# Eight products of constants in front of TensorE's wait for the low part of s

### What is the reference?

```python
def layer(x, ctx, mask, ...):
    x = x + xattn(layernorm(x), ctx, ctx, mask, Wq, Wk, Wv, Wo)   # softmax(q k^T / sqrt(32)) v, then Wo
    x = x + ffn(layernorm(x), ...)
    return x

def ffn(x, Win, bin_, W1, b1, W2, b2, Wout, bout):
    s = einsum('btd,dm->btm', x, Win) + bin_          # 64 numbers a row
    h = relu(s[..., None] * W1 + b1)                  # 64 x 16
    g = einsum('btmh,mh->btm', h, W2) + b2
    return einsum('btm,md->btd', g, Wout) + bout
```

### What was edited?

Before the wait for the low part of s, and behind the wait for the free bank (which now comes first), TensorE writes eight products of 128 x 128 by 512 columns into the bank of `ffn_pre` 0. Their operands are constants, the spread matrix and a piece of the transposed Wq. The product of `ffn_pre` 0 starts the bank anew, so nothing reads their result.

```diff
+IDLE = 8
...
             def ffn_pre(step, j):
+                tr.wait_free(pe, step, "pre", j)
                 if j == 0:
+                    for _ in range(IDLE):
+                        pe.matmul(tr.bank(step, "pre", j), spread[:, j, :], wqT[:, 0, 0, :], start=True, stop=True)
                     mm.wait_read(pe, step, "s", 0)
-                tr.wait_free(pe, step, "pre", j)
                 pe.matmul(tr.bank(step, "pre", j), spread[:, j, :], s_parts[:, :], start=True, stop=True)\
                     .then_inc(tr_ready, 1)
```

### What did one profiled run look like?

One profiled execution on the slowest core, in us unless ns is written; L12 is line 12 of the kernel. 1 busy time (PEld: TensorE's weight loads), 2 busy tenths in 40 slices (PEclk: granted clock), 3 DMA queues, 4 the chain that ended last, 5 costly groups with the idle time before them and its releaser, 6 DMA issues.

```text
span 878.5 us, 17231 instructions
## 1 busy us (share of the span) xinstructions
PE 752.8 (86%) x6482; PEld 352.6 (40%) x6482; DVE 625.4 (71%) x1134; ACT 515.9 (59%) x833; POOL 619.6 (71%) x627
## 2 busy tenths in 40 slices
PE   6777759898989898999989898989898998979455
PEld 4433425353534444443435353534344443424121
DVE  2236468787878787887878787878888787787322
ACT  2425434848384766757474948385765758473513
POOL 6115396969697886979796969697796979595720
PEclk9889969899999999999989999989999998999877
DMA  8523454594849595777668584959486866565511
GB/s 331 149 53 80 87 119 86 113 203 108 205 81 210 109 190 111 179 147 169 132 134 193 114 187 103 218 91 202 99 184 143 183 119 120 85 132 85 132 49 72
DMA packets 329676, 120.95 MB, mean 138 GB/s; under 512 B 317295, under 2 KB 317959, under 8 KB 329595
## 3 DMA queue, kind: packets, MB, share of 16 engines
q1 hardware_dynamic: 329019, 119.22, 62.9%
q10 hardware_dynamic: 576, 0.64, 0.2%
HBM read 22.77 MB, written 16.78 MB: 45 GB/s over the span
## 4 chain that ended last, share of the span: by engine, by line
PE 48%; DVE 13%; ACT 12%; POOL 11%; issue 8%; DMA 6%; SPq 1%; POOLq 0%; ACTq 0%; DVEq 0%
PE mm_banks L1626 11%; PE tr_banks L1626 11%; PE mm_banks L1730 5%; PE mm_banks L1684 5%; PE lg_banks L1665 4%; ACT inner L985 3%; PE mm_banks L1740 3%; DMA xT<-x_parts 3%; PE lg_banks L1658 3%; POOL xr L713 2%; POOL h_space L703 2%; ACT x_normed L916 2%; PE tr_banks L1721 2%; DVE stats L1348 2%; DVE xr L1345 2%
## 5 line engine op out<-in xcount | busy, mean ns | idle before, releaser
L1626 PE MATMUL tr_banks<-xT,wqT 128*128 128x512 f16 x768 | 182.7, 390 | 11.9 <-DMA xT<-x_parts 9.3
L736 POOL TENSOR_TENSOR p_parts<-probs,p_parts 128x616 f16<-128x616 f32 x128 | 171.9, 1357 | 26.0 <-ACT p_parts L965 25.8
L1626 PE MATMUL mm_banks<-woT,aT 128*128 128x512 f16 x768 | 171.1, 379 | 6.7 <-issue 4.5
L730 POOL TENSOR_TENSOR probs<-probs,row_inv 128x616 f32<-128x616 f32 x128 | 154.6, 1217 | 5.0
L957 ACT ACTIVATE probs<-probs 128x616 f32<-128x616 f32 x128 | 91.1, 712 | 64.2 <-DVE probs L1316 63.7
L1316 DVE TENSOR_TENSOR probs<-lg_banks,row_max 128x616 f32<-128x616 f32 x128 | 102.4, 800 | 34.7 <-POOL p_parts L736 24.5
L1312 DVE TENSOR_REDUCE row_max<-lg_banks 128x8 f32<-128x616 f32 x128 | 99.8, 779 | 29.0 <-PE lg_banks L1665 29.0
L1626 PEld LDWEIGHTS tr_banks<-xT,wqT 128*128 128x128 f16 x768 | 74.0, 100 | 114.5 <-issue 35.2
L937 ACT ACTIVATE h_space<-xr,shift,rstd 128x512 f32<-128x512 f32 x64 | 48.9, 805 | 115.8 <-POOL shift L693 115.8
L1326 DVE TENSOR_REDUCE row_sum<-probs 128x8 f32<-128x616 f32 x128 | 98.1, 786 | 21.1 <-ACT probs L957 19.6
L1626 PEld LDWEIGHTS mm_banks<-woT,aT 128*128 128x128 f16 x768 | 72.9, 98 | 99.8 <-issue 14.6
(11 more groups left out here) (92 smaller groups left out, 977.8 us busy)
## 6 DMA issues: line engine op xcount, KB each, us to landing
xr<-in_x SPq DMA_DIRECT2D x32, 512.0 KB, 5.1
out_x<-xr SPq DMA_DIRECT2D x32, 512.0 KB, 3.1
v_now<-v_blocks SPq DMA_DIRECT2D x6, 384.0 KB, 5.4
pT<-p_parts SPq DMA_TRANSPOSE x128, 3.7
k_blocks<-kT_all SPq DMA_DIRECT2D x64, 19.2 KB, 3.0
pT<-in_L_xattn_Wk SPq DMA_DIRECT2D x1, 1024.0 KB, 9.0
wq_raw<-in_L_xattn_Wq SPq DMA_DIRECT2D x1, 1024.0 KB, 12.9
qT<-in_L_xattn_Wv SPq DMA_DIRECT2D x1, 1024.0 KB, 15.0
```

The lines of the kernel that those rows point to most:

```text
L730: pool.tensor_tensor(block_of(k), block_of(k), inv, ALU.mult).then_inc(probs_ready, 1)
L736: pool.tensor_tensor(p_parts[:, k % PS, 1, 0:2 * LW], probs[:, k % 4, :], p_parts[:, k % PS, 0, 0:2 * LW], ALU.subtract).then_inc(p_lowere ...
L1626: last = pe.matmul(bank, stationary(a, c), moving(b, c), start=(n == 0), stop=(n == len(passes) - 1))
```

### How long did it take before?

| what | value |
|---|---|
| time, median of 3 (lowest to highest) | 879.2 us (878.3 to 879.46) |
| the profiled execution's own time, and its span | 880.34 us, 878.5 us |
| TensorE busy | 752.8 us (86%) |
| VectorE, GpSimd, ScalarE busy | 625.4, 619.6, 515.9 us |
| granted TensorE clock, mean over the span | 0.931 |
| TensorE idle before line 1721, ended by VectorE's line 1370 | 44.0 us in 16 waits |
| spread products (line 1721), 128 of them: min, median, max | 379, 390, 634 ns |

### What was predicted before the run?

VectorE sets the wait itself, so only the slow TensorE clock behind it could be saved: fourteen drops at 0.9 us make 13 us, two thirds counted, 879.2 - 9 = 870 us, range 862 to 881.

### Faster or slower?

About level: a run takes 0.45% less time than it did.

The changed kernel takes 874.4 us, the median of five runs (873.64 to 875.32), against 878.71 us for the kernel before in the same comparison (five runs, 874.28 to 879.46). The ratio is 0.9955, with a 95% interval of 0.9936 to 0.9973: 4.3 us faster, where 9 us was forecast. The profiled execution took 873.64 us with a span of 871.9 us.

The account below looks back on a forecast made before the run.

Parts of the forecast that it names:

- a third taken off: Of 13 us for fourteen drops, two thirds (9 us) counted: later VectorE and GpSimd waits and the drain take some.
- The products fit: In TensorE's wait for the low part of s: eight products take 1.72 us of 1.93 us, ending just before it.
- The clock: Behind the wait for s: low after 14 of 16 waits, back after 5 to 6 us; products should keep it up.
- The price of a fall: First spread product to end of second g block: 10.85 us undisturbed, 11.79 us slow, so about 0.9 us a drop.
- a step at full clock waits for ScalarE instead: Behind the wait for s: why a drop costs about 0.9 us, not the 2.5 us from the products alone.
- the drain has other rests that lower the clock: In the drain: other rests lower the clock, one reason to count 9 us instead of 13 us.

### Why the clock stayed up and the gain was half of the forecast

The forecast was 9 us: a fall of TensorE's clock behind each of fourteen waits, priced at 0.9 us, with a third taken off. The measured gain is 4.3 us (interval 2.4 to 5.6), and it does not come from where it was forecast. In the thirteen looped steps the kept clock is worth nothing that can be measured. They took 612.59, 612.85 and 613.55 us in three traces with the products there, against 611.07 to 614.16 us in five traces without them, 612.59 us on average. With the products in the looped steps alone the time was 0.9984 of that of the kernel before, without any products (only the order of the waits changed) 0.9983.

The part that the products are shown to bring comes from the last three steps. With the products there alone the kernel took 874.88 us, 0.9956 of the kernel before, as the changed kernel with 0.9955: 0.27% less than without any products, about 2.4 us (the intervals of these two ratios overlap a little, 0.9938 to 0.9975 and 0.9968 to 0.9999). In the traces these steps and the end took 101.73 to 102.29 us in four with the products there (mean 102.03), and 102.35 to 104.53 us in four without them (mean 103.50), about 1.5 us.

Where the other 2 to 3 us come from is open. The order of the two waits went with 1.5 us when it was changed alone. The lead-up, from the start of the program to the first spread product, took 160.16 us in one trace of the kernel before and 157.50 us in another, and 157.47 and 157.62 us in the two of the changed kernel. When the kernel before had the short form it took 874.53 us, 0.5 us more than the changed kernel in the same comparison (874.03 us). But the kernel with products in the last steps alone had the long form in its trace (159.78 us) and still took 874.92 us, so the lead-up does not explain the rest by itself. Why the changed kernel was in the short form each time it was traced is open too; its five timed runs lie within 1.7 us, those of the kernel before spread over 5.2 us.

**The products fit.** The prediction counted 1.72 us for eight products in 1.93 us of waiting. They took 1.90 us from the first start to the last end, the first product that is needed came 2.83 us after the input projection as before. Right.

**The clock.** It was to stay up. In the 5 us behind the wait it was below 0.95 in twelve of thirteen looped steps before and in none after. Right. But the prediction has it come back after 5 to 6 us, and in nine of the twelve the mean over the first 5 us is 0.66 to 0.69: it was at 1.2 GHz for a part of them only.

**The price of a fall was the step that failed.** "So a drop costs about 0.9 us" was read from two steps of one trace: 10.85 us from the first spread product to the end of the second g block (the products that read the last ReLUs) in the undisturbed sixth one, 11.79 us in the slow seventh one. These are different steps. The seventh takes 11.32 us in the changed kernel, at a clock of 1.00 throughout, so half of the difference is not the clock's. The other half, 0.47 us, is, and ScalarE waited 0.35 us for TensorE in it; but this was one of only three looped steps in which the clock stayed at 0.50 for the whole 5 us. When the seventh step had a mean of 0.66, in another trace of the kernel before, it took 11.32 us as well. Of the eleven slow ones among the first twelve steps of the kernel before, five took 10.86 to 10.94 us, no longer than the undisturbed one. Over these twelve steps the stretch averages 11.29 and 11.18 us in two traces of the kernel before, 11.08 and 11.14 us in two of the changed kernel: about 0.1 us a step in place of 0.9 us.

ScalarE sets this stretch: the ReLUs that read the spread products start 2.36, 3.07 and 1.93 us apart in a slow step that cost nothing and 2.36, 3.06 and 1.93 us apart in a fast one. What TensorE loses at 1.2 GHz it takes out of its own waits for ScalarE in the first g block (1.65 us long in that slow step, 2.31 us in the fast one). The prediction named this ("a step at full clock waits for ScalarE instead") and still left 0.9 us of the loss on the path. The test that shows the slack: 2.15 us of extra products per step in this place, at the full clock, cost 0.61 us a step in the traces, so that about seven tenths were absorbed.

**A faster ScalarE alone did not let the clock pay.** With half of the ReLU work left out the looped steps took 607.88 us without the products and 608.10 us with them, one trace each. In a typical step TensorE came 0.57 us earlier out of this stretch, and in the seventh step it then waited 0.47 us longer for data of GpSimd (0.82 us, without the products 0.35 us). Behind ScalarE the next engine stands close; what the clock would be worth with both shortened was not tried.

**The last steps** were counted as a loss ("the drain has other rests that lower the clock"), and there the products do gain. In the last step no softmax is left, and ScalarE waits for TensorE: 5.04 us in the rows before, 3.45 us in those after. ScalarE in the last step of the kernel before, with its idle time in brackets:

```profile
860.67 0.78 ACT L985 ACTIVATE inner<-tr_banks,inner_cols,w_div 128x512 f32<-128x512 f32 x1 [2.21 <-PE tr_banks L1721]
861.95 2.26 ACT L985 ACTIVATE inner<-tr_banks,inner_cols,w_div 128x512 f32<-128x512 f32 x3 [0.50 <-PE tr_banks L1721]
866.54 2.79 ACT L985 ACTIVATE inner<-tr_banks,inner_cols,w_div 128x512 f32<-128x512 f32 x4 [2.33 <-PE tr_banks L1721]
```

and in the changed kernel:

```profile
855.07 2.79 ACT L986 ACTIVATE inner<-tr_banks,inner_cols,w_div 128x512 f32<-128x512 f32 x4 [1.99 <-PE tr_banks L1724]
859.31 2.79 ACT L986 ACTIVATE inner<-tr_banks,inner_cols,w_div 128x512 f32<-128x512 f32 x4 [1.46 <-PE tr_banks L1724]
```

TensorE in the 5 us from the first spread product of that step, in the kernel before:

```profile
860.02:865.02 5.00, 4.55 (x13) 0.50 0.26 105
```

and in the changed kernel:

```profile
854.64:859.64 5.00, 4.35 (x16) 1.00 0.26 105
```

From the first spread product to the end of the second g block this step took 10.40 and 9.42 us in two traces of the kernel before, at granted clocks of 0.50 and 0.66 in the first 5 us, and 8.55 us in both of the changed kernel, at 1.00. So here every step of the clock shows in the time. The part of it that reaches the end is smaller: the whole last step took 18.48 and 17.51 us before, 17.26 and 17.17 us after.

**The order of the two waits**, which the change also turns round, went with 0.17% less time when it was changed alone (interval 0.01 to 0.32%). That is 1.5 us, less than the 2.66 us between the two forms of the lead-up, and it can't be told from them.

The Trainium skill, on the page "TensorE: Matmul & The Clock Gate", section "HAM oscillation — how this bites in real kernels", counts the penalty of a slow clock as the throttled time by one minus the ratio of the clocks. An estimate by that page: a mean granted clock of 0.931 over 878.5 us means 121 us at half speed, one of 0.966 over 871.9 us 59 us, and half of the difference would be 31 us of gain. The trace does not agree: the kernel gained 4.3 us, since most of the time that TensorE got back was time in which it would have waited for another engine.

### What carries over to other kernels?

Work that keeps TensorE's clock up in a wait pays only where TensorE sets the pace behind the wait: look first whether the engine that reads its results stands idle there until TensorE delivers. Price an event that comes in many steps by all of them, and compare a step with the same step of another trace, not with its neighbour; the steps without any fall of the clock (10.86 to 11.86 us here) spread as widely as the effect read from the pair. And before a difference of half a per cent is explained, cut both traces into stretches: here the largest piece of the 6.6 us between the first two traces lay ahead of the change, and a second trace of the kernel before was as short there.

### What did the runs show of the hardware that was not expected?

The fall of the clock is not fixed by the length of the wait: idle waits of 2.72 to 2.84 us brought it down in twelve of thirteen looped steps of the kernel before and left it at 1.00 in one of 2.84 us. With eight products in the wait, and so idle pieces of at most 0.9 us, it never fell in the 5 us behind the waits of the looped steps in any of the four kernels that had them there.

The same 32 products of the setup, the K projection, took 10.85 us in one execution of the kernel before and 8.53 us in another. These products in 4 us of the first trace and of the second (from:to, length, busy, products, granted clock, DMA share, GB/s):

```profile
15.00:19.00 4.00, 4.00 (x8) 1.00 1.03 414
```

```profile
15.00:19.00 4.00, 4.00 (x17) 1.00 1.04 416
```

TensorE worked at half the rate in the first, although the view gives a granted clock of 1.00 for both. That 1.00 is no measurement there: the records of the granted clock in the first trace begin at 19.56 us, with full speed. Until 19.1 us its products start 0.51 us apart, from 19.6 us on 0.26 us. In the second trace the records begin at 13.60 us, before the first of these products (14.59 us), and they start 0.26 us apart from the second one on. All eleven traces are of these two kinds: in the six with 10.3 to 11.0 us for the 32 products the records begin at 18.1 to 20.3 us, in the five with 8.5 to 8.9 us at 13.1 to 13.8 us. So the long lead-up is the one in which the clock first rose late. Why it rose late in one execution and early in another of the same kernel was not found.
